# Interaction network with two layers: layer one's first pair moved to the head of each chunk, the summed pair's last step to sixth place, and half of the x_arr spread ahead of two rot loads

**Profile.** The page is one execution under the profiler, slowest core; times in us unless marked ns, Lnnn a source line. Parts: engine busy times, 40 slices in busy tenths (PEclk is TensorE's granted clock), DMA queues, the critical chain, the costliest instruction groups (busy, mean ns, idle before and its releaser), DMA issues.

```text
span 2176.9 us, 24873 instructions
## 1 busy us (share of the span) xinstructions
PE 2119.0 (97%) x6364; PEld 1199.8 (55%) x6364; DVE 1934.5 (89%) x912; ACT 1350.3 (62%) x4751; POOL 842.0 (39%) x707
## 2 busy tenths in 40 slices
PE   3999999999999999999999999999999999999998
PEld 1455555555555555555555555555555555555554
DVE  2899999999998999989999999999999999988991
ACT  1466666666666666666666666666666766666653
POOL 4334434434534434434434434434434434433100
PEclk8899999999999999999999999999999999999999
DMA  6788888878878778878889788878778888878860
GB/s 199 170 203 217 203 196 209 209 190 224 202 187 208 195 192 221 200 193 207 204 196 218 196 199 213 206 194 220 205 194 216 203 200 209 207 188 204 200 146 0
DMA packets 124158, 426.90 MB, mean 196 GB/s; under 512 B 25601, under 2 KB 25985, under 8 KB 115826
## 3 DMA queue, kind: packets, MB, share of 16 engines
q1 hardware_dynamic: 92562, 322.24, 56.8%
q0 software_dynamic: 31584, 104.51, 22.7%
HBM read 195.97 MB, written 12.60 MB: 96 GB/s over the span
## 4 chain that ended last, share of the span: by engine, by line
PE 84%; DMA 6%; DVE 3%; SPq 3%; issue 2%; ACT 1%; POOL 1%; DVEq 0%; ACTq 0%; POOLq 0%
PE ps L642 61%; PE ps L623 20%; DMA x_arr<-x 4%; SPq L223 2%; PE ps L633 1%; DVE z L411 1%; DMA z_parts<-leftover 1%; DVE z_low L419 1%; POOL gathered L292 1%; DVE leftover L396 1%; ACT x L514 1%; DMA rot<-field_rows 1%; PE ps L732 1%; SPq L220 0%; PE ps L726 0%
## 5 line engine op out<-in xcount | busy, mean ns | idle before, releaser
L457 DVE TENSOR_TENSOR z<-x_arr,rot 128x2048 f32<-128x2048 f32 x512 | 1153.7, 2285 | 81.2 <-DMA x_arr<-x 71.9
L642 PE MATMUL ps<-z,w_sb 128*128 128x512 f32 x2048 | 920.1, 592 | 0.0
L642 PEld LDWEIGHTS ps<-z,w_sb 128*128 128x128 f32 x2048 | 387.7, 189 | 391.6 <-issue 368.2
L521 ACT ACTIVATE ps<-ps,b_sb 128x64 f32<-128x64 f32 x2048 | 588.2, 303 | 13.8 <-PE ps L642 7.0
L292 POOL DMA_INDIRECT gathered<-in_table,row_no x256 | 522.5, 2041 | 73.0 <-issue 68.5
L559 ACT ACTIVATE z_high<-z 128x2048 fp32r<-128x2048 f32 x192 | 370.2, 1928 | 252.8 <-DVE z L457 247.8
L419 DVE TENSOR_TENSOR z_low<-z,z_high 128x2048 fp32r<-128x2048 f32 x192 | 439.1, 2287 | 87.6 <-ACT z_high L559 87.6
L623 PE MATMUL ps<-z,w_sb 128*128 128x512 f32 x1024 | 465.0, 597 | 23.4 <-DVE z L411 23.2
L521 ACT ACTIVATION_READ_ACCUMULATOR ps<-ps,b_sb 128x1 f32 x2048 | 468.9, 229 | 0.0
L306 POOL DMA_DIRECT2D gates<-ids_sb x128 | 66.5, 519 | 983.6 <-ACT z_parts L505 649.2
L623 PEld LDWEIGHTS ps<-z,w_sb 128*128 128x128 f32 x1024 | 193.9, 191 | 251.9 <-issue 215.7
(11 more groups left out here) (45 smaller groups left out, 955.4 us busy)
## 6 DMA issues: line engine op xcount, KB each, us to landing
rot<-field_rows SPq DMA_DIRECT2D x256, 512.0 KB, 7.1
x_arr<-x SPq DMA_DIRECT2D x128, 512.0 KB, 7.6
x_arr<-x SPq DMA_DIRECT2D x256, 256.0 KB, 6.1
zs<-z POOLq DMA_DIRECT2D x64, 1024.0 KB, 10.8
fields<-field_rows SPq DMA_DIRECT2D x63, 512.0 KB, 4.1
leftover<-field_rows SPq DMA_DIRECT2D x64, 256.0 KB
z_parts<-leftover POOLq DMA_DIRECT2D x64, 256.0 KB, 3.6
field_rows<-gathered POOLq DMA_DIRECT2D x62, 128.0 KB, 4.7
```

The costliest lines, as they stand in the source:

```text
L457: dve.tensor_tensor(z[:, SLOT2[p], :, :], x1_arr[:, k, 2 * ARR[p]:2 * ARR[p] + 2, :], rot[:, k, TILE[p]:TILE[p] + 1, :].to_broadcast([P, 2 ...
L521: last = act.activation(ps[rows, half, at:at + D], ps[rows, half, at:at + D], ACT.Relu, bias=bias[rows, :], accum_out=sums[rows, e:e + 1])
L642: last = pe.matmul(ps2[k % 2][:, half, :], w[:, a, :], tile[:, a, half * HALF:(half + 1) * HALF], start=(begin and a == 0 and m == 0), sto ...
```

**Starting point.**

| | before |
|---|---|
| median of 3 runs | 2170.8 us |
| profiled execution: its time, its span | 2178.57 us, 2176.9 us |
| busy PE, DVE, ACT, POOL | 2119.0, 1934.5, 1350.3, 842.0 us |
| mean granted TensorE clock | 0.995 |
| ReLU of layer one (L514), 62 of them: first and last start | 109.3 and 2093.0 us |
| z product from x_arr and rot (L457), mean | 2285 ns |
| z product from fields and rot (L411), mean | 2290 ns |
| low part z_low (L419), mean | 2287 ns |
| z5 (L396), in the chain | 1.22 us |
| high part z_high (L559), mean | 1928 ns |
| zs<-z addition, issue to landing | 10.8 us |
| first wait for x_arr ends, then first PE piece at L623 in the chain | 53.39 and 59.31 us |
| DMA engines' mean busy share, 500 to 1000 us | 0.82 |

**Computes.**

```python
def _cin_layer(h, h0, W, b):
    x = jnp.einsum('bhd,bmd,ohm->bod', h, h0, W.reshape(W.shape[0], Hn, Mn)) + b[None, :, None]
    return jax.nn.relu(x)
x1 = _cin_layer(h0, h0, W1, b1)               # 32 x 32 fields -> 128
direct2 = _cin_layer(x1[:, :64], h0, W2, b2)  # 64 x 32 -> 128
z = jnp.sum(jnp.concatenate([x1[:, 64:], direct2], axis=1), axis=-1)
h = jnp.concatenate([z, dense_ctx], axis=1)
h = jnp.maximum(h @ W_top1 + b_top1, 0.0)     # then W_top2, W_top3
```

**Modification.** On VectorE and TensorE the first layer-one pair of chunk c+1 comes first in phase c. TensorE takes the last step (7) of the chunk before only behind that pair. The last step of the summed pair 0 moves from seventh to sixth. SyncE issues the first half of the x_arr spread ahead of rot tiles 0 and 1, and the second half where both were, ahead of tile 2.

```diff
-PE_ORDER = (1, 2, 3, 4, 5, 6, 0, 7)
+PE_ORDER = (1, 2, 3, 4, 5, 0, 6, 7)
-X1_BEFORE = 2
+X1_BEFORE = (0, 2)
...
-            def spread_x1(i, k):
-                sp.wait_ge(x1_ready, 2 * i + k + 1)
-                if exists(i, k, 2):
-                    sp.wait_ge(z2_ready, PAIRS2 * (2 * i + k - 1))
+            def spread_x1(i, k, order):
                 s = k % 2
-                for u in range(2):
-                    sp.dma_start(x1_arr[:, s, u, :], repeated(u, 0, 32)).then_inc(x1_arr_here[s][0], 16)
-                for r in range(2):
+                if order == 0:
+                    if exists(i, k, 2):
+                        sp.wait_ge(z2_ready, PAIRS2 * (2 * i + k - 1))
+                    sp.wait_ge(x1_ready, 2 * i + k + 1)
                     for u in range(2):
-                        sp.dma_start(x1_arr[64 * r:64 * r + 64, s, 2 + u, :],
-                                     repeated(u, 16 * (1 - r), 16)).then_inc(x1_arr_here[s][1], 16)
+                        sp.dma_start(x1_arr[:, s, u, :], repeated(u, 0, 32)).then_inc(x1_arr_here[s][0], 16)
+                else:
+                    for r in range(2):
+                        for u in range(2):
+                            sp.dma_start(x1_arr[64 * r:64 * r + 64, s, 2 + u, :],
+                                         repeated(u, 16 * (1 - r), 16)).then_inc(x1_arr_here[s][1], 16)
...
                 for t in range(4):
-                    if t == X1_BEFORE:
-                        spread_x1(i, k + 1)
+                    if t in X1_BEFORE:
+                        spread_x1(i, k + 1, X1_BEFORE.index(t))
                     sp.wait_ge(z2_ready, PAIRS2 * (2 * i + k) + TILE_READ[t])
                     load_rot(i, k + 2, t)
...
             def phase(i, k):          # VectorE
+                products1(i, k + 1, 0)
                 products2(i, k, 0)
                 if exists(i, k, 1):
                     low(i, k - 1, 2)
                 products16(i, k + 1)
-                products1(i, k + 1, 0)
                 products2(i, k, 1)
...
             def phase(i, k):          # TensorE
                 pair1(i, k + 1, 0)
+                if exists(i, k, 1):
+                    pair2(i, k - 1, PE_ORDER[-1])
                 pair2_minus(i, k, 0)
                 pair2(i, k, PE_ORDER[0])
                 pair1(i, k + 1, 1)
                 apart16(i, k + 1)
-                for p in PE_ORDER[1:]:
+                for p in PE_ORDER[1:-1]:
                     pair2(i, k, p)
```

More of the change, by code:

```diff
@@ L253, in phase @@
                 for t in range(4):
-                    if t == X1_BEFORE:
-                        spread_x1(i, k + 1)
+                    if t in X1_BEFORE:
+                        spread_x1(i, k + 1, X1_BEFORE.index(t))
                     sp.wait_ge(z2_ready, PAIRS2 * (2 * i + k) + TILE_READ[t])
                     load_rot(i, k + 2, t)
-            spread_x1(0, 0)
+            for order in range(2):
+                spread_x1(0, 0, order)
             phase(0, 0)
@@ L265, in _ @@
                 phase(i, 1)
-            spread_x1(LOOPS, 1)
+            for order in range(2):
+                spread_x1(LOOPS, 1, order)
             sp.wait_ge(z2_ready, PAIRS2 * (CH - 1))
@@ L710, in _ @@
             phase(LOOPS, 0)
+            pair2(LOOPS, 0, PE_ORDER[-1])
             pair2_minus(LOOPS, 1, 0)
```

**After the run.** The edit cost 4.9% of the run time.

The changed kernel takes 2279.85 us (median of 4 runs, 2277.42 to 2282.09) against 2170.62 us of the kernel before: ratio 1.0491, 95% interval 1.0469 to 1.0513. Its profiled span is 2278.9 us, 102.0 us more, at a mean granted clock of 0.996 against 0.995, so the clock does not explain the difference.

A forecast was written before the change was run, and what follows sets the result against it. TensorE was taken to bound the steady part at 32.3 us a chunk, with 14 us lost to a loop through x_arr. 2170.8 - 9 (pace) - 4 (start) = 2158 us, range 2149 to 2180.

The forecast's parts named there:

- What bounds the steady part of the kernel before: Steady chunks: TensorE bounds them with 32.3 us of work a chunk, against a pace of 32.52 us.
- The loop's work: Loop from ReLU through x_arr, VectorE and TensorE: without its transfers about 20.6 us, the ahead-moved product counted.
- the tiles' landing: Rot tiles 0 and 1, queued behind x_arr's first half: landing some 10.8 us after the ReLU's end, 11.7 us allowed.
- The chain that I had read: Sampled chunk before: x_arr landed at 1033.2, TensorE got its layer-one pair at 1041.6, 32.70 us after the one before.
- 0.9 us of slack: Loop through the rot tiles: landing at 10.8 us against 11.7 us allowed, so slack by about 1 us.
- The way to the other side: x_arr's half and two rot tiles take 12.3 us after the ReLU; loop 32.9 us, time 2190; slower given 0.19.
- The start: Kernel start: first product no longer waits for the x_arr landed at 53.4, saving about 4 us before TensorE's stream is dense.
- The tail: Kernel end: keeps its order but for step 0; no term of its own in the sum.
- The 9 us of lost pace: Steady chunks: of 14 us lost in all, about 0.22 us a chunk, 9 us come back as the loop goes slack.

**Why the prediction was wrong.**

The forecast was 2158 us, 13 us faster, with 0.66 on faster; the kernel came out at 2279.85 us, outside the range of 2149 to 2180.

- **The main cause.** The change puts layer one's first product at the head of VectorE's chunk and, in the same step, puts x_arr's first half (1 MB) ahead of the two rot tiles which that product reads. The tiles land 13.8 us after layer one's ReLU, VectorE waits 4.07 us for them in each chunk, and through the last split pair and the ReLU this closes a loop of 34.08 us, against 32.3 us of TensorE's work. With the tiles put back ahead of x_arr and all else kept, the kernel took 2156.65 us, ratio 0.9906. With half of the bytes in front left out, 2179.02 us.
- **What bounds the steady part of the kernel before: right.** TensorE's 32.3 us a chunk was read from its matmuls. The run with the tiles ahead again has a pace of 32.30 us.
- **The loop's work: right.** I had said 20.6 us without the transfer, and that the product needs rot tiles now queued behind x_arr. The changed kernel shows 20.33 us.
- **The step that failed: the tiles' landing, put at some 10.8 us after the ReLU with 11.7 allowed.** It measured 13.8. I had let x_arr's half profit from two things, and it landed no sooner. The rot tiles taken from in front of it gave nothing: its landing was 9.55 us after the ReLU before and 9.48 after. The zs addition was to drain sooner, but GpSimd issued it 7.48 us before the ReLU's end in both kernels (its landing in the changed kernel is not in the trace). The 1 MB of tiles then lands another 4.3 us later. The chain that I had read showed x_arr landing 10.3 us after the ReLU (1022.94 to 1033.22), so 10.8 left half a microsecond for that megabyte. The error of 3 us is far more than the 0.9 us of slack that I had claimed, and a loop that misses by 2 us is paid 61 times.
- **The way to the other side: the mechanism right, the size short.** I named a landing 12.3 us after the ReLU, a loop of 32.9 us and 2190 us at 0.19. The same loop came, 1.2 us a chunk longer. I had reasoned from 7.1 us for a rot tile "alone". That is a median over tiles issued in pairs with other transfers in flight, and gives no landing behind 1 MB: the two tiles landed 6.65 us after the ReLU with nothing of x_arr in front of them, and 13.8 with 1 MB.
- **The start: right in kind, half in size.** I counted 4 us. The third ReLU starts 7.9 us earlier (101.4 against 109.3 us). The tail did not move (83.9 us both times).
- **The 9 us of lost pace that I counted back: there, but for the engines' orders alone.** With the tiles ahead of x_arr again, the pace fell from 32.52 to 32.30 us, 13 us in all, and the start gave 8.5 us.

The two parts of the change do not add up. The queue's order alone in the kernel before gave 2176.51 us, ratio 0.999: no change, since VectorE started the product 15.7 us after the ReLU there and the tiles landed at 14.1. The engines' orders alone gave 0.9906. Together they gave 1.0491.

This was also not the late issue. With the ReLU still awaited, but the tiles issued ahead of x_arr, they landed 6.65 us after it and the kernel took 2162.75 us.

In the sampled chunk of the changed kernel the four transfers landed in the order of their issue: x_arr's two parts 6.5 and 9.6 us after the ReLU, the tiles 10.8 and 13.6. In 1025.9 to 1039.6 us SyncE's queue moved 2.74 MB and GpSimd's 0.52, at 238 GB/s together. The Trainium skill says in "DMA: Bandwidth & Descriptors", section "Queues, rings and completion order", that each DMA engine consumes the descriptors of one ring in ring order, and that it takes turns between queue rows by packets. By that rule SyncE's tiles stand behind x_arr's first half on the engines that both use, and GpSimd's traffic takes a share beside them. The trace agrees as far as the landings and bytes just given go; the turns by packets no run here shows.

What stays open: why the price is uneven. The first half of the megabyte in front moved the tiles' landing by 4.95 us, the second by 2.2. One tile taken from behind x_arr moved it by 1.45, and holding x_arr's second half back by 1.1, with a new wait beside it. Nor was VectorE's order tried without TensorE's.

**What to carry to other kernels.**

When an instruction is moved to the front, ask for each of its inputs which transfer brings it, and where that transfer now stands in its queue: a load that was harmless late becomes the start of the loop. Where transfers queue up behind one event, read from the trace when the one in front lands, counted from the event, and put the next one well behind that: here the second megabyte came 4.3 to 5.2 us later. Take nothing off for what used to be ahead unless a row shows that it delayed them. And time the two halves of such a change apart: here one gained 0.9%, the other did nothing, and both together lost 4.9%.

**What the runs showed of the hardware.**

A megabyte issued behind another transfer landed 4.3 to 5.2 us after it, whichever of the two went first. Medians, us after the ReLU's end:

| issued after the ReLU, in this order | the one in front lands | the 1 MB behind it lands | distance |
|---|---|---|---|
| x_arr's half (1 MB), two tiles (the changed kernel) | 9.48 | 13.80 | 4.3 |
| the same, with the engines' old orders | 9.63 | 14.10 | 4.5 |
| half of x_arr's half (0.5 MB), two tiles | 6.49 | 11.60 | 5.1 |
| two tiles (1 MB), x_arr's half | 6.65 | 11.81 | 5.2 |

The size of the whole was a poor scale. Two 0.5 MB parts of x_arr and two 0.5 MB tiles landed after 13.8 us. With one tile taken from behind the ReLU the last landed after 12.35, and with half of x_arr's bytes left out after 11.6: a quarter of the bytes less, 11 to 16% of the time less.

SyncE's issue took longer the more was ahead of it in the queue. The two rot issues took 1.33 us together with nothing of x_arr in front, 3.95 us behind 0.5 MB and 6.34 us behind 1 MB (medians 1.33, 3.81 and 6.12). Here is the first of these, from the run that awaits the ReLU and issues the tiles first:

```profile
1012.10 1.33 SPq L211 DMA_DIRECT2D rot<-field_rows  x2
1013.53 1.21 SPq L221 DMA_DIRECT2D x_arr<-x  x2
1014.79 9.04 SPq L225 DMA_DIRECT2D x_arr<-x  x4
```

In these runs a long issue was thus a sign that much of its queue was still ahead.
